# Second attention of a two-layer kernel: another order of three low parts on VectorE, and its steps written out

**Profiler page.** How to read it: one execution, slowest core, us unless ns; L and a number is a source line. 1 busy time by engine, 2 the same in 40 slices (tenths; PEclk the granted TensorE clock), 3 DMA queues, 4 the chain that set the end, 5 groups by cost and what they waited for, 6 DMA issues and landing times.

```text
span 1107.1 us, 18196 instructions
## 1 busy us (share of the span) xinstructions
PE 986.6 (89%) x5894; PEld 861.1 (78%) x5894; DVE 805.6 (73%) x1785; ACT 414.1 (37%) x1025; POOL 451.7 (41%) x633
## 2 busy tenths in 40 slices
PE   5899958999993889999998999999899999999876
PEld 4677736777773788888887888888788898888755
DVE  5767886656659867777775877777677777777676
ACT  5133354333324333333332333334233433333553
POOL 6965163111106643433433333433343343475452
PEclk9999969999996999999999999999999999999898
DMA  9410101111103001011011011011010010011002
GB/s 349 152 64 36 58 1 58 58 58 57 67 1 144 11 1 58 1 39 59 1 40 60 1 39 58 1 38 59 2 39 18 41 39 1 30 55 33 1 1 76
DMA packets 12046, 52.71 MB, mean 48 GB/s; under 512 B 1712, under 2 KB 2096, under 8 KB 8880
## 3 DMA queue, kind: packets, MB, share of 16 engines
q1 hardware_dynamic: 11952, 51.47, 13.0%
HBM read 49.37 MB, written 2.10 MB: 46 GB/s over the span
## 4 chain that ended last, share of the span: by engine, by line
PE 67%; DVE 18%; issue 8%; POOL 4%; ACT 2%; DMA 0%; DVEq 0%; ACTq 0%; SPq 0%; POOLq 0%
PE bank L1172 16%; PE bank L1174 16%; PE bank L1173 15%; PE bank L1277 5%; PE bank L1278 5%; DVE q_by_sin L1026 3%; PE bank L1440 2%; PE bank L1400 2%; PE bank L1283 2%; PE bank L1284 2%; DVE pT_lo L1030 2%; DVE q_by_cos L1021 2%; DVE stats L796 2%; DVE stats L811 1%; DVE xn_lo L832 1%
## 5 line engine op out<-in xcount | busy, mean ns | idle before, releaser
L598 POOL TENSOR_SCALAR probs<-probs,row_inv 128x128 f32<-128x128 f32 (+1 forms) x256 | 104.9, 433 | 140.0 <-DVE row_inv L1145 140.0
L557 POOL TENSOR_TENSOR qT<-q_by_cos,q_by_sin 128x512 f32<-128x512 f32 x64 | 82.5, 1290 | 194.8 <-DVE q_by_sin L1026 194.8
L736 ACT ACTIVATE probs<-probs,neg_max 128x128 f32<-128x128 f32 (+1 forms) x256 | 113.6, 445 | 97.5 <-DVE neg_max L1055 97.5
L1021 DVE TENSOR_TENSOR q_by_cos<-bank,cos_sin_T 128x512 f32<-128x512 f32 x64 | 44.2, 691 | 108.7 <-PE bank L1174 107.2
L1400 PE MATMUL bank<-ident,probs 128*128 128x128 f32 x384 | 60.8, 284 | 34.8 <-DVE pT_lo L1030 27.1
L1026 DVE TENSOR_TENSOR q_by_sin<-bank,cos_sin_T 64x512 f32<-64x512 f32 x128 | 88.2, 689 | 4.0
L722 ACT ACTIVATE pT_hi<-bank 128x512 fp32r<-128x512 f32 x96 | 57.2, 597 | 71.2 <-PE bank L1400 71.2
L1172 PE MATMUL bank<-xn_hi,qkv_odd_hi 128*128 128x256 f32 x256 | 74.7, 292 | 5.9 <-issue 5.9
L1047 DVE CUSTOM_DVE_ANT_0 probs<-bank,masks 128x128 f32<-128x128 f32 (+1 forms) x256 | 78.0, 351 | 1.5 <-PE bank L1440 0.5
L728 ACT ACTIVATE oT_hi<-bank 128x512 fp32r<-128x512 f32 x64 | 37.6, 588 | 109.7 <-PE bank L1174 109.6
L1400 PEld LDWEIGHTS bank<-ident,probs 128*128 128x128 f32 x384 | 44.4, 144 | 43.0 <-DVE pT_lo L1030 34.6
(11 more groups left out here) (182 smaller groups left out, 3308.5 us busy)
## 6 DMA issues: line engine op xcount, KB each, us to landing
f_raw<-f_w SPq DMA_DIRECT2D x14, 768.0 KB, 4.4
wo_raw<-a_wo SPq DMA_DIRECT2D x8, 1024.0 KB, 4.8
qkv_even_raw<-l_qkv SPq DMA_DIRECT2D x4, 1536.0 KB, 7.5
qkv_odd_raw<-l_qkv SPq DMA_DIRECT2D x4, 1536.0 KB, 6.7
lwo_even_raw<-l_wo SPq DMA_DIRECT2D x4, 1024.0 KB, 4.8
lwo_odd_raw<-l_wo SPq DMA_DIRECT2D x4, 1024.0 KB, 4.8
a_raw<-a_w SPq DMA_DIRECT2D x8, 320.0 KB, 3.1
x<-x_in SPq DMA_DIRECT2D x8, 256.0 KB, 4.5
```

The source lines that it names most:

```text
L557: nc.gpsimd.tensor_tensor(qT[:, b % 2, :, 2 * j:2 * j + 2, :].rearrange("p t h c -> p h t c"), q_by_cos[:].rearrange("p (h t c) -> p h t c ...
L598: nc.gpsimd.tensor_scalar(probs[:, c], probs[:, c], row_inv[:, j:j + 1], 1.0, ALU.mult, ALU.mult).then_inc(probs_set, 1)
L736: nc.scalar.activation(probs[:, c], probs[:, c], ACT.Exp, bias=neg_max[:, j:j + 1], scale=SCALE, accum_out=row_sum[:, j:j + 1]).then_inc(e ...
L1021: nc.vector.tensor_tensor(by_cos, q, cos_sin_T[:, 0, None, :].to_broadcast([P, G // 2, 2 * P]), ALU.mult).then_inc(q_cos, 1)
```

**Timings so far.**

| | before |
|---|---|
| measured, median of 3 | 1110.93 us (1108.82 to 1111.33) |
| profiled execution, first to last instruction | 1107.1 us |
| instructions | 18196 |
| TensorE matmuls (PE), busy | 986.6 us (89%) |
| VectorE (DVE), busy | 805.6 us (73%) |
| GpSimd (POOL), busy | 451.7 us (41%) |
| ScalarE (ACT), busy | 414.1 us (37%) |
| granted TensorE clock, 450 to 960 us | 0.99 to 1.00 |

**Task.**

```python
def _layernorm(x, axis=-1, eps=1e-05):
    m = jnp.mean(x, axis=axis, keepdims=True)
    v = jnp.var(x, axis=axis, keepdims=True)
    return (x - m) / jnp.sqrt(v + eps)

def _L1_attn_ref(x, wq, wk, wv, wo):          # N_Q_HEADS 32, N_KV_HEADS 8, HEAD_DIM 128, SLIDING_WINDOW 128
    B, S, _ = x.shape                         # 4, 256
    G = N_Q_HEADS // N_KV_HEADS
    sm_scale = HEAD_DIM ** (-0.5)
    q = (x @ wq).reshape(B, S, N_Q_HEADS, HEAD_DIM)
    k = (x @ wk).reshape(B, S, N_KV_HEADS, HEAD_DIM)
    v = (x @ wv).reshape(B, S, N_KV_HEADS, HEAD_DIM)
    pos = jnp.arange(S)
    q = _rope(q, pos)
    k = _rope(k, pos)
    qg = q.reshape(B, S, N_KV_HEADS, G, HEAD_DIM)
    scores = jnp.einsum('bqhgd,bshd->bhgqs', qg, k) * sm_scale
    i = pos[:, None]
    j = pos[None, :]
    allowed = (j <= i) & (j > i - SLIDING_WINDOW)
    neg = jnp.finfo(scores.dtype).min
    scores = jnp.where(allowed[None, None, None], scores, neg)
    attn = jax.nn.softmax(scores, axis=-1)
    out = jnp.einsum('bhgqs,bshd->bqhgd', attn, v).reshape(B, S, N_Q_HEADS * HEAD_DIM)
    return out @ wo

# in reference(), x is 4 x 256 x 512, float32
x = x + _layernorm(_L0_attn_ref(_layernorm(x), ...))   # attention over a memory matrix
x = x + _layernorm(_L0_ffn_ref(_layernorm(x), ...))    # ternary gated feed-forward, 1792 wide
x = x + _layernorm(_L1_attn_ref(_layernorm(x), ...))   # the change is here
x = x + _layernorm(_L1_ffn_ref(_layernorm(x), ...))    # dequantized 512 x 512 product
return x
```

**Change tried.** In `slot` of VectorE the low part of the second query tile (`q1T_lo`, with its wait for `q1_hi_set`) is taken out of its place behind `kT_lo` and put behind `pT(1)`, ahead of `v_lo`. So the order there is `kT_lo`, `pT(0)`, `k_by_cos`, `k_by_sin`, `pT(1)`, `q1T_lo`, `v_lo`, `pT(2)`. `slots` no longer uses the loop: all engines write out the same 34 slots, and the values that semaphores are waited for are constants. The new condition for `second` is true for u from 1 to 32, and that for `third` from u = 2 on, as before.

```diff
--- before.py
+++ after.py
@@ -280,17 +280,10 @@
 
 
 
-        def slots(eng, slot):
-            for b in range(4):
-                slot(0, 0, b, True, b >= 1, b >= 2)
-            with eng.Fori(0, (KV - 2) // 2) as i:
-                for s in range(2):
-                    for b in range(4):
-                        slot(2 * i + 1 + s, (1 + s) % 2, b, True, True, True)
-            for b in range(4):
-                slot(KV - 1, (KV - 1) % 2, b, True, True, True)
-            slot(KV, KV % 2, 0, False, True, True)
-            slot(KV, KV % 2, 1, False, False, True)
+        def slots(slot):
+            for u in range(TILES // 2 * KV + 2):
+                g, b = divmod(u, CHUNKS)
+                slot(g, g % 2, b, g < KV, 1 <= u <= CHUNKS * KV, u >= 2)
 
         def wait_apart(eng, semaphore, value):
 
@@ -600,7 +593,7 @@
                 if norming:
                     sums(3, u - 3 - 4 * (KV - 1))
 
-            slots(pool, slot)
+            slots(slot)
             for s in range(CHUNKS - 1, STEPS):
                 norm_step(3, s)
             norm(4)
@@ -768,7 +761,7 @@
                 if third and isinstance(u, int) and u - 3 >= 4 * (KV - 1):
                     norm_step(3, u - 3 - 4 * (KV - 1))
 
-            slots(act, slot)
+            slots(slot)
             for s in range(CHUNKS - 1, STEPS):
                 norm_step(3, s)
             norm(4)
@@ -1087,9 +1080,6 @@
                         dve.wait_ge(score_done, 3 * v)
                     nc.vector.tensor_tensor(kT_lo[:], bank[2][:, 0:2 * P], kT_hi[:].bitcast(F32), ALU.subtract)\
                         .then_inc(k_lo_set, 1)
-                    dve.wait_ge(q1_hi_set, v + 1)
-                    nc.vector.tensor_tensor(q1T_lo[:], qT[:, (b - 1) % 2, 1, :, :], q1T_hi[:].bitcast(F32),
-                                            ALU.subtract).then_inc(q1_lo_set, 1)
                 if third:
                     pT(0)
                 if first:
@@ -1102,6 +1092,10 @@
                         nc.vector.tensor_tensor(dst[:], kv[:, :, 0, :, :], tab, ALU.mult).then_inc(done, 1)
                 if third:
                     pT(1)
+                if second:
+                    dve.wait_ge(q1_hi_set, v + 1)
+                    nc.vector.tensor_tensor(q1T_lo[:], qT[:, (b - 1) % 2, 1, :, :], q1T_hi[:].bitcast(F32),
+                                            ALU.subtract).then_inc(q1_lo_set, 1)
                 if first:
                     dve.wait_ge(v_hi_set, u + 1)
                     kv = bank[(3 * b + 1) % 2][:, :].rearrange("p (t a d) -> p t a d", t=2, a=2)
@@ -1147,7 +1141,7 @@
                     add(0)
                 if third:
                     add(1)
-            slots(dve, slot)
+            slots(slot)
             def add_odd(s):
 
                 t = 2 * s + 1
@@ -1500,7 +1494,7 @@
                     turn(3, range(2))
 
             turn(2, range(4))
-            slots(pe, slot)
+            slots(slot)
 
 
             def last_layer(t):
```

**Effect.** The kernel now needs 3.9% less time.

| | before | after |
|---|---|---|
| measured, median | 1110.95 us (1108.82 to 1111.33) | 1067.34 us (1064.71 to 1068.86) |
| profiled execution, first to last instruction | 1107.1 us | 1062.9 us |
| instructions | 18196 | 17175 |
| PE busy | 986.6 us (89%) | 976.5 us (92%) |
| DVE busy | 805.6 us (73%) | 781.2 us (73%) |

The ratio is 0.9612, with a 95% interval of 0.9594 to 0.9629. The medians are 43.6 us apart (43.1 by the ratio), and the time lies outside the predicted range of 1075 to 1093. (Of the kernel before, 4 runs are in this comparison.)

A forecast was written before the change was run, and what follows sets the result against it. The prediction took TensorE to set the pace in the second attention, back to back except for one hole in nearly every step. It summed 1110.9 - 25 (hole) - 3 (loop turns) to about 1083 us, range 1075 to 1093.

The forecast's parts named there:

- the hole's 25 us: Second attention, TensorE's wait before the third transposes: 31 holes, 27.1 us, close but for some 2 us, 25 us gained.
- the loop's 3: Second attention's loop turns, seen as "issue" waits: written-out steps remove about 3 us, half of 5.9 us.
- a shorter `q1T_lo` is worth nothing at its new place: VectorE behind pT(1): it waits for project_q(1) anyway, idle 1.20 us before q_by_cos, so shortening gains nothing on the path.
- feared late instructions: TensorE, 24 steps of fresh code: 1.4 us each, 34 us, time near 1117 us; chance of slower 0.06.

**Why the prediction was wrong in its size.**

1083 us were forecast and 1067.34 measured, 43.6 us less than before where 28 were expected. The direction was right, and so was the hole that closes. Two terms of the sum were too small, the hole's 25 us and the loop's 3, and why the hole was there was seen only in part.

**The main cause.** The low part of the second query tile stood ahead of the low part of the first turned probabilities on VectorE, and it overlapped with GpSimd's sum into `qT`, which stretched it from 0.68 to 1.63 us. The third set of transposes writes the bank that the first low part is read out of; the bank came free late, and TensorE stood still between the second and the third set in nearly every step. With the new order alone, the loop kept, the kernel took 1076.38 us, 31.3 us less than before by the ratio of 0.9718, and a middle step 20.10 us instead of 21.22.

**The price of the hole was too low (25 us instead of 31.3).** It was taken from the idle time in the list of waits, 27.1 us over 31 holes or 0.87 us each, less 2 us for a residue. That idle time begins at the end of the last matmul, and a matmul of 128 columns is listed with 0.27 us while the next one can start 0.11 us after it. From start to start the hole cost more: in a middle step the two sets took 2.18 us before (786.56 to 788.74) and 1.04 us after (from 754.79), 1.14 us less, and the step as a whole became 1.12 us shorter. Thirty such steps give 34 us, near the 31.3 measured (2.5 us either way); in a middle step nothing of the hole was left.

**The loop was worth 12.3 us, not 3.** With the steps written out and the old order kept, the kernel took 1096.89 us, a ratio of 0.9889 to the kernel before. The prediction gave half of 5.9 us of "issue", idle time for which the profile shows no wait, to the loop of this stage; the waits around the two turns hold 2.6 and 3.3 us, which is all of it. And the idle time was only part of the price: behind the two turns of the kernel before, TensorE ran at a granted clock of 0.57 over 4.0 us and of 0.50 over 2.9 us, and the two steps with a turn were 4.6 and 5.2 us longer than the others, 9.8 us together. Another 0.1 us went from each of the other looped steps (21.22 to 21.12 us), where `q1T_lo` ran for 1.55 us when written out and for 1.63 in the loop.

**That a shorter `q1T_lo` is worth nothing at its new place was wrong.** The prediction took the 1.20 us for which VectorE was idle before the second `q_by_cos` as room for it. The 1.64 us that `q1T_lo` took before do not fit into them. In the changed kernel it took 0.68 us there, and 0.39 us of idle time were left. Most of what is gone is `q1T_lo` itself: with the hole closed in the other way, by holding GpSimd's sum back in the old order, VectorE still idles 1.19 us there. With `q1T_lo` computed twice at its new place, 0.68 us more against 0.39 us of room, a middle step took 20.33 us instead of 20.10 and the kernel 1070.78 us, 6.5 us more than the changed kernel by the ratios (0.9671 and 0.9612). By an estimate from these rows, a `q1T_lo` still stretched by 0.95 us would have cost some 0.5 us a step there (0.95 less the 0.39 left). That it ran in 0.68 us was part of the gain.

**The overlap, more than the place, made the hole.** The prediction named the 1.64 us of `q1T_lo` beside `pT_lo`'s 0.68, but not what stretched it, and so reckoned with the move alone. With the old order, written-out steps and GpSimd's sum held back until `q1T_lo` was written, the kernel took 1071.67 us, 23.7 us less than the written-out steps alone (ratios 0.9675 and 0.9889); the new order with written-out steps gave 30.7 us (0.9612 and 0.9889). So about four fifths of that gain are the overlap.

**The feared late instructions did not come.** The strongest way to a slower kernel was fresh code in 24 more steps, at 1.4 us each. In the changed kernel the profile has TensorE busy for 100.00 us of 100 in the middle of the stage.

**Open.** The profiles of before and after already differ by 2.5 us when the second attention starts (first transposes of k at 371.2 and 368.7 us), in blocks whose code is the same. In the other profiles they start at 370.0 to 372.3 us, without a pattern that follows either part. So the sum of the parts is only good to a few us. From the first step to the last, written-out steps shorten the stage by 12.9 us with the old order (663.2 to 650.3) and by 7.1 us with the new one (628.0 to 620.9). With the old order the turns are 9.8 us of it, the other looped steps some 2, and the first two steps 1.0. With the new order the turns are 8.0 us, since behind one of them the clock did not fall, the other looped steps nothing, and the first two steps became 0.8 us longer. Why the clock fell behind three of the four turns and not behind the fourth is not shown.

**What to carry to other kernels.**

Price a hole in TensorE's stream from start to start of the matmuls around it, not by the idle time that the list of waits shows, and look at the granted clock behind it. Before an operation is moved, ask why it is long: one that takes twice the time of its equals is perhaps held by another engine, and moving either of the two will do. And an operation that is moved into an engine's idle time must fit in with the time that it takes there: of 1.20 us only 0.39 were left here, and the next 0.68 us cost 0.23 us a step.

**What the runs showed of the hardware that was not expected.**

- A VectorE subtraction with both inputs in SBUF that starts while GpSimd adds two SBUF tensors is held until GpSimd is done. GpSimd's row of the step before the change, in the timeline:

```profile
...
785.58 1.29 POOL L557 TENSOR_TENSOR qT<-q_by_cos,q_by_sin 128x512 f32<-128x512 f32 x1 [7.25 <-DVE q_by_sin L1026]
```

  In the kernel before, `q1T_lo` is listed from 785.78 for 1.64 us and GpSimd's sum from 785.58 for 1.29, so `q1T_lo` ended 0.55 us after GpSimd did (787.42 against 786.87). So it was in all 30 steps of the kernel before in which the two overlap (0.54 or 0.55 us after). GpSimd's sum took no longer than elsewhere (1.29 us with and without overlap). `pT_lo`, with one input in PSUM, is not held: 0.69 us from 754.21 while GpSimd's sum ran from 753.72 to 755.02. The Trainium skill says in "SBUF — State Buffer", section "Who interferes with whom", that VectorE with two SBUF inputs contends with a GpSimd instruction that reads SBUF, and that one with at most one SBUF input, outside some modes, does not. The trace agrees with both. It is not that the two work on `qT`: a subtraction on VectorE that shares no tile with GpSimd's operation is held too, in the kernel before from 969.78 for 1.09 us where its equals take 0.68, until 0.54 us after GpSimd's (970.33). VectorE's row, then GpSimd's:

```profile
...
969.78 1.09 DVE L1076 TENSOR_TENSOR lwo_odd_lo<-lwo_odd_raw,lwo_odd_hi 128x512 fp32r<-128x512 f32 x1
...
```

```profile
...
969.32 1.01 POOL L587 TENSOR_SCALAR d_hi<-dq_f 128x512 fp32r<-128x512 f32 x1
...
```

  Where VectorE's subtraction starts first, it is not held: the `lwo_odd_lo` just before took 0.68 us from 969.17, with GpSimd's `d_hi` starting at 969.32. The blocked time is listed as busy time of VectorE, not as idle.
- A turn of the loop cost TensorE 3.5 to 5.2 us a time in four turns of two kernels. Behind three of them the clock was lower, which is about a third of the price in the one that is shown (1.7 us of 4.6). Behind the fourth, in the kernel with the new order and the loop kept, the clock stayed at 1.00 after a pause of 2.15 us, where the pauses at the others were 2.13 to 2.39 us; that was the turn that cost 3.5 us.
